# A graph network's second layer: edge tiles multiplied as three products of rounded parts

**Trace summary.** One profiled execution on the slowest core, in us unless ns is written; L12 is line 12 of the kernel. 1 busy time (PEld: TensorE's weight loads), 2 busy tenths in 40 slices (PEclk: granted clock), 3 DMA queues, 4 the chain that ended last, 5 costly groups with the idle time before them and its releaser, 6 DMA issues.

```text
span 2974.4 us, 98088 instructions
## 1 busy us (share of the span) xinstructions
PE 2844.4 (96%) x21004; PEld 2637.9 (89%) x21005; DVE 2663.2 (90%) x9089; ACT 2724.4 (92%) x8134; POOL 1056.7 (36%) x1057
## 2 busy tenths in 40 slices
PE   2999999999999799999999999999899999999999
PEld 1888888888888799999999999999799999999998
DVE  4999999999998699999999999999588888888888
ACT  2999999999998699999999999999699999999999
POOL 3222222222220444444444344430444444444441
PEclk7999999999999899999999999999899999999999
DMA  3888888888887798888888888887799999999998
GB/s 85 244 259 263 257 258 261 259 258 260 259 254 225 211 273 271 266 273 269 268 272 271 268 269 272 270 267 242 220 305 304 306 307 305 303 298 309 305 304 281
DMA packets 575461, 792.38 MB, mean 266 GB/s; under 512 B 56759, under 2 KB 347058, under 8 KB 575346
## 3 DMA queue, kind: packets, MB, share of 16 engines
q1 hardware_dynamic: 534218, 675.06, 74.1%
q0 software_dynamic: 40928, 115.88, 13.1%
q10 hardware_dynamic: 200, 0.20, 0.0%
HBM read 469.96 MB, written 320.96 MB: 266 GB/s over the span
## 4 chain that ended last, share of the span: by engine, by line
PE 70%; SPq 9%; ACT 8%; issue 5%; DMA 5%; DVE 3%; ACTq 0%; POOL 0%; DVEq 0%; POOLq 0%
PE ps_z L834 18%; PE ps_z L843 13%; PE ps_z L815 12%; PE ps_m L843 9%; PE ps_z L811 7%; PE ps_t L794 5%; ACT n_hT L947 4%; DMA rows_in<-z 3%; PE ps_t L781 3%; ACT z_sq L977 3%; SPq L581 3%; SPq L504 3%; SPq L582 2%; PE ps_m L794 1%; PE ps_m L792 1%
## 5 line engine op out<-in xcount | busy, mean ns | idle before, releaser
L947 ACT ACTIVATE n_hT<-ps_t,shift_c,scale_c 128x256 f32<-128x256 f32 x1564 | 835.0, 566 | 79.7 <-PE ps_t L794 79.2
L843 PE MATMUL ps_z<-wT,n_hT 128*128 128x128 f32 (+1 forms) x4692 | 826.4, 312 | 3.0 <-ACT n_hT L947 1.6
L843 PEld LDWEIGHTS ps_z<-wT,n_hT 128*128 128x128 f32 x4692 | 679.6, 192 | 56.6 <-ACT n_hT L947 10.9
L815 PE MATMUL ps_z<-win,sel 96*128 96x256 f32 (+1 forms) x3128 | 672.7, 337 | 0.0
L679 POOL DMA_INDIRECT edge_rows<-z,idx_ring x330 | 500.1, 1515 | 205.2 <-POOL idx_ring L674 141.5
L1271 DVE TENSOR_TENSOR acc_sq<-acc_sq,z_sq 128x512 f32<-128x512 f32 (+1 forms) x782 | 530.4, 678 | 11.4 <-ACT z_sq L970 10.6
L968 ACT ACTIVATE z_sb<-ps_z 128x512 f32<-128x512 f32 (+1 forms) x782 | 472.1, 604 | 54.9 <-PE ps_z L843 29.1
L815 PEld LDWEIGHTS ps_z<-win,sel 96*128 96x128 f32 x3128 | 471.1, 190 | 24.1
L970 ACT ACTIVATE z_sq<-ps_z 128x512 f32<-128x512 f32 (+1 forms) x782 | 472.7, 604 | 0.0
L794 PE MATMUL ps_t<-ident_r,rows_in 128*128 128x128 f32 x3128 | 406.5, 253 | 40.6 <-DMA rows_in<-z 40.3
L834 PE MATMUL ps_z<-w_hi,n_hT_hi 128*128 128x256 f32 x1564 | 444.7, 284 | 0.0
(11 more groups left out here) (173 smaller groups left out, 5366.9 us busy)
## 6 DMA issues: line engine op xcount, KB each, us to landing
z<-z_sb SPq DMA_DIRECT2D x390, 512.0 KB
rows_in<-z SPq DMA_DIRECT2D x390, 512.0 KB
win<-y SPq DMA_DIRECT2D x782, 96.4 KB, 2.9
y<-y_sb SPq DMA_DIRECT2D x196, 257.0 KB, 4.1
x_sb<-in_x SPq DMA_DIRECT2D x195, 256.0 KB, 3.2
x_sb<-in_x POOLq DMA_DIRECT2D x195, 256.0 KB
out_dram<-z_sb SPq DMA_DIRECT2D x195, 256.0 KB
win<-y SPq DMA_DIRECT2D x391, 48.4 KB, 5.4
```

Source lines behind the costliest of these rows:

```text
L815: pe.matmul(ps[0:q, j * W:(j + 1) * W], sel[0:k, v, j, 0:q], win[0:k, u, 0:W], start=(j == 0), stop=False, skip_group_check=True)
L843: mm = pe.matmul(ps[0:q, j * W:(j + 1) * W], hT, wT[:, 2 * l + (kind == "n"), c, 0:W], start=(kind == "e" and j == 0 and c == 0), stop=(j ...
L947: ins = act.activation(r.hT_sb[:, v, c, :, 0:q], a, ACT.Relu, bias=shift_c[:, l - 1, c:c + 1], scale=scale_c[:, l - 1, c:c + 1], accum_out ...
```

**Starting point.**

| what | value |
|---|---|
| median of three runs | 2969.69 us (2964.27 to 2971.05) |
| the profiled execution | 2976.19 us, span 2974.4 us |
| TensorE busy | 2844.4 us (96%) |
| VectorE busy | 2663.2 us (90%) |
| ScalarE busy | 2724.4 us (92%) |
| GpSimd busy | 1056.7 us (36%) |
| mean DMA rate | 266 GB/s |

**Computes.**

```python
def _mean_agg(x, src, dst, n):
    msg_sum = jax.ops.segment_sum(x[src], dst, num_segments=n)
    cnt = jax.ops.segment_sum(jnp.ones((src.shape[0], 1), x.dtype), dst, num_segments=n)
    return msg_sum / jnp.maximum(cnt, 1.0)
def _sage_conv(x, src, dst, Wl, bl, Wr):
    agg = _mean_agg(x, src, dst, x.shape[0])
    return agg @ Wl.T + bl + x @ Wr.T
...
h = _sage_conv(h, src, dst, Wl0, bl0, Wr0)
h = jax.nn.relu(_batch_norm(h, gamma0, beta0))
h = _sage_conv(h, src, dst, Wl1, bl1, Wr1)
h = jax.nn.relu(_batch_norm(h, gamma1, beta1))
h = _sage_conv(h, src, dst, Wl2, bl2, Wr2)
return jax.nn.log_softmax(h, axis=-1)
...
h = jnp.maximum(_layernorm(x, axis=-1), 0.0)
x = x + gnn(h)
```

**Patch.** The edge pair's product in the second layer takes the three-product form that the nodes have. ScalarE evicts each half of the transposed pair twice, once into `e_hT_hi` (float32r, so rounded) and once into `e_hT` (fp32). VectorE subtracts the first from the second into `e_hT_lo`. The ring of `e_hT_hi` has three slots, that of `e_hT_lo` one.

```diff
-        parts_of = {k: [sb(f"{k}_hT_{part}", [P, slots, 2, 2, P], F32R) for part in ("hi", "lo")] for k, slots in (("e", 1), ("n", R))}
+        parts_of = {k: [sb(f"{k}_hT_{part}", [P, slots, 2, 2, P], F32R) for part, slots in (("hi", R), ("lo", 1 if k == "e" else R))] for k in "en"}
...
-                        if SPLIT[l] and kind == "n":
+                        if SPLIT[l]:
                             pe.wait_ge(r.parts, i + 1)
                             hi, lo = r.hT_parts
-                            side, p = 1, v % hi.shape[1]
+                            side = int(kind == "n")
                             for j in range(2):
                                 for c in range(CH[l]):
                                     for h, wt in ((hi, w_hi), (lo, w_hi), (hi, w_lo)):
-                                        mm = pe.matmul(ps[0:q, j * W:(j + 1) * W], h[:, p, c, j, 0:q], wt[:, side, c, 0:W],
-                                                       start=False,
+                                        mm = pe.matmul(ps[0:q, j * W:(j + 1) * W], h[:, v % h.shape[1], c, j, 0:q], wt[:, side, c, 0:W],
+                                                       start=(kind == "e" and j == 0 and c == 0 and h is hi and wt is w_hi),
                                                        stop=(j == 1 and c == CH[l] - 1 and wt is w_lo), skip_group_check=True)
...
                         act.wait_ge(r.turned, i + 1)
-                        after(act, r.parts if SPLIT[l] and kind == "n" else r.prod, i, R)
+                        after(act, r.parts if SPLIT[l] else r.prod, i, R)
+                        if SPLIT[l] and kind == "e":
+                            after(act, r.prod, i, R)
+                            for c in range(CH[l]):
+                                act.activation(r.hT_parts[0][:, v, c, :, :], r.turns[0][:, 2 * c * P:2 * (c + 1) * P].rearrange("p (j n) -> p j n", j=2),
+                                               ACT.Relu, bias=shift_c[:, l - 1, c:c + 1], scale=scale_c[:, l - 1, c:c + 1])
...
                     def lower(i, u, t, v, w):
 
                         q = filled(i) if kind == "n" else P
-                        p = v % hi.shape[1]
-                        dve.wait_ge(s_hT_hi[kind], i + 1)
-                        dve.tensor_tensor(lo[:, p, :, :, 0:q], r.hT_sb[:, v, :, :, 0:q], hi[:, p, :, :, 0:q].bitcast(F32),
+                        if kind == "e":
+                            dve.wait_ge(r.hT, i + 1)
+                            after(dve, r.prod, i, 1)
+                        else:
+                            dve.wait_ge(s_hT_hi[kind], i + 1)
+                        dve.tensor_tensor(lo[:, v % lo.shape[1], :, :, 0:q], r.hT_sb[:, v, :, :, 0:q], hi[:, v, :, :, 0:q].bitcast(F32),
                                           ALU.subtract).then_inc(r.parts, 1)
...
-                                [(-1, STORE[1] - 1, message_sums)],
+                                [(1, STORE[1] + 3, lower), (-1, STORE[1] - 1, message_sums)],
```

More of the change, by code:

```diff
@@ L1214, in upper @@
                         q = filled(i) if kind == "n" else P
-                        p = v % hi.shape[1]
                         dve.wait_ge(r.hT, i + 1)
-                        after(dve, r.prod, i, hi.shape[1])
-                        dve.tensor_copy(hi[:, p, :, :, 0:q], r.hT_sb[:, v, :, :, 0:q]).then_inc(s_hT_hi[kind], 1)
+                        after(dve, r.prod, i, R)
+                        dve.tensor_copy(hi[:, v, :, :, 0:q], r.hT_sb[:, v, :, :, 0:q]).then_inc(s_hT_hi[kind], 1)
                     def lower(i, u, t, v, w):
                         q = filled(i) if kind == "n" else P
-                        p = v % hi.shape[1]
-                        dve.wait_ge(s_hT_hi[kind], i + 1)
-                        dve.tensor_tensor(lo[:, p, :, :, 0:q], r.hT_sb[:, v, :, :, 0:q], hi[:, p, :, :, 0:q].bitcast(F32),
+                        if kind == "e":
[4 more added lines that the diff above has]
+                        dve.tensor_tensor(lo[:, v % lo.shape[1], :, :, 0:q], r.hT_sb[:, v, :, :, 0:q], hi[:, v, :, :, 0:q].bitcast(F32),
                                           ALU.subtract).then_inc(r.parts, 1)
```

**Effect.** Faster: a run takes 0.82% less time than it did.

The kernel after takes 2946.32 us (median of four runs, 2942.16 to 2947.04), before 2969.0 us: ratio 0.9918, 95% interval 0.9904 to 0.9932. It is 23 us faster, where 27 us slower was forecast. The profiled run has a span of 2945.3 us.

What follows compares the result with a forecast made beforehand. The prediction took ScalarE to bound the second layer after the change: 11.37 us per period against 11.11 us, 0.26 us more, 98 times, adds 25 us for 2995 us. It predicted 2996 us, range 2973 to 3026 us.

Steps and rivals of the forecast that it cites:

- TensorE sets the pace before: Second layer before the change: TensorE busy throughout both stretches at full clock, so it paces the layer, 11.11 us per period.
- the bound passes from TensorE to ScalarE: Second layer after the change: ScalarE at 11.37 us per period becomes the limit, above TensorE's 10.93 us.
- TensorE's saving: Edge pair's product, second layer: twelve rounded matmuls replace eight fp32 ones, about 0.18 us less per period.
- ScalarE's need: Second layer, per period: 10.33 us busy plus 1.04 us for the pair's second eviction, 11.37 us.
- The other term: ScalarE's busy time per period in the second layer before the added eviction, 10.33 us.
- the way to a shorter time: Second layer: the doubled eviction fits, TensorE stays the bound, 18 us saved, 2952 us; faster by over 0.2% had chance 0.09.
- A packed ScalarE overlaps its instructions a little more: ScalarE in the second layer: overlap takes some off the 0.26 us period growth, left against VectorE's delays; no size given.
- The same for VectorE: Second layer, per period: VectorE's 10.38 us plus a 0.68 us subtraction make 11.06 us, above TensorE's new need.
- the added work takes some of the gain back: Second layer: second eviction (1.04 us) and subtraction (0.68 us) put ScalarE and VectorE above TensorE's new 10.93 us per period.

**Why the prediction was wrong.**

**The cause of the outcome.** TensorE paced the second layer, and the edge pair's product became shorter on it: eight fp32 matmul instructions gave way to twelve of rounded parts, 0.12 us apart. With that part alone, and neither the second eviction nor the subtraction, the kernel took 2939.82 us against 2968.45 us, the whole gain and more; the complete change takes 2946.32 us. The period of four blocks and one pair went from 11.18 us to 10.92 us in the mean, 98 times. The added work on ScalarE and VectorE alone, with the product left in fp32, took 2967.72 us against 2968.45 us: nothing. With both parts together ScalarE sets the pace, at 10.93 us per period, which is still less than the 11.18 us of before.

**Right: TensorE sets the pace before.** It was busy in all of both stretches, the added work alone cost nothing, and with TensorE's part alone the period fell to 10.89 us.

**Right: the bound passes from TensorE to ScalarE.** It does, if only by 0.03 us per period: TensorE alone allows 10.893 us, ScalarE 10.926 us. In the kernel after, ScalarE's records end 10.93 us apart from period to period throughout; TensorE goes at 10.89 us at first and at 10.93 us later. Two more activations per pair lengthened the period by 0.91 us, their full price.

**Mis-sized: TensorE's saving.** The forecast had 0.18 us per period, from weight loads: eight of them end 1.61 us after the first starts, and twelve rounded matmuls take 1.44 us (the difference is 0.17). The loads run ahead of the matmuls that follow, so their end is not the end of the product. From the pair's first matmul to the next window matmul, the transposes between them the same, it was 2.02 us before and is 1.74 us after: 0.28 us. The mean periods say 0.29 us (11.18 against 10.89 with TensorE's part alone). The forecast's own period, 11.11 us, came from counting 18 pairs in 200 us, too coarse for differences of this size; from start to start over 71 pairs it is 11.18.

**The step that failed: ScalarE's need, "That makes 11.37 us, more than today's whole period."** It is 10.93 us, less than the 11.18 us of the old period, and with that the sign of the forecast turns: 98 x (11.18 - 10.93) = 25 us shorter, where 25 us longer had been summed. Both terms of the 11.37 us added up recorded durations. An activation of 128x256 was recorded at 0.57 to 0.58 us in the kernel before, but a queued one starts 0.45 us after it. So the second eviction of a pair costs about 0.90 us (start to start in the trace after; 0.89 us by the step from two to four further activations per pair), not 1.04. The other term, 10.33 us for all the rest, is then 10.93 - 0.90 = 10.03 us: it held the last 0.1 us or so of the instructions that had no queued successor, and that tail costs nothing once the next one is queued. The forecast did see the way to a shorter time, overlap that closes up so that the doubled eviction fits, and gave it 2952 us but a small chance. "A packed ScalarE overlaps its instructions a little more" was taken as a correction to the sum, when it was 0.44 us in 11.37, more than the 0.26 us that decided the sign. That way was itself right only in part, as it had TensorE stay the bound. Its 2952 us lies near the measured 2946.32 us because two errors offset each other in part: TensorE's saving was set too low (0.18 for 0.29 us), and what ScalarE takes back of it was left out.

On the overlap the Trainium skill says as much: "ScalarE: Activation LUTs", section "What ACT_TABLE_LOAD costs", has back-to-back ACTIVATEs overlap by about 93 ns; here it is about 0.12 us (0.57 recorded, 0.45 apart), and the measurement decides. "Perfetto Trace Analysis", section "Optimizing Scalar/DVE Operations", in the Trainium skill, says that the profiled latency includes a write acknowledgement that overlaps with the next instruction; the records here agree, 0.12 us of overlap on ScalarE and 0.08 us on VectorE.

**The same for VectorE.** Its subtraction is recorded at 0.68 us, and the forecast added that to 10.38 us to reach 11.06, above TensorE's need. In the trace after, a queued one is followed 0.60 us later:

```profile
1307.97 0.68 DVE L1278 TENSOR_TENSOR acc_sq<-acc_sq,z_sq 128x512 f32<-128x512 f32 x1
1308.69 0.43 DVE L1222 CAST n_hT_hi<-n_hT 128x512 fp32r<-128x512 f32 x1
...
1310.49 0.68 DVE L1278 TENSOR_TENSOR acc_sq<-acc_sq,z_sq 128x512 f32<-128x512 f32 x1
1311.09 0.68 DVE L1232 TENSOR_TENSOR e_hT_lo<-e_hT,e_hT_hi 128x512 fp32r<-128x512 f32 x1
1311.70 0.68 DVE L1266 TENSOR_TENSOR acc_y<-acc_y,y_sb 128x512 f32<-128x512 f32 x1
```

Once in each period VectorE waits a little: in the first two lines the next instruction comes after 0.72 us in place of 0.60. Without that wait its period is 10.92 - 0.12 = 10.80 us (an estimate from this trace), so VectorE needs less than the 10.89 us of TensorE and the 10.93 us of ScalarE, and not 11.06.

**Right in kind: the added work takes some of the gain back.** With ScalarE and VectorE relieved, the second layer's stretch was 1096.4 us, with them loaded 1101.0. That 4.6 us is what the added work costs. By the forecast's sums it would have been 98 x (11.37 - 10.93) = 43 us, where 10.93 was its figure for TensorE's need. Both engines were relieved in that one run, but the periods tell them apart: VectorE's 10.80 us would fit under TensorE's 10.89, ScalarE's 10.93 does not.

**What to carry to other kernels.**

That the bound passes to a second engine does not say that the kernel gets slower. What counts is whether the second engine's need lies above or below the old period, here 10.93 us against 11.18. Take that need from the distances between instructions that are queued behind each other, and not from busy time or mean durations: by those it was 11.37 us, and the sign of the outcome hung on it. Price the added instruction the same way, by the distance to its queued successor (0.45 us, not 0.52 or 0.58). Where the engine is never idle, the distance between the ends of records many periods apart gives its need; the starts can run ahead of it. And once an engine is this full, the next addition costs its full price: two more activations per pair, about 0.90 us of ScalarE, took the kernel from 2946.32 to 3028.78 us.

**What the runs showed of the hardware that was not expected.**

Recorded durations on ScalarE grow with its backlog. The mean of the node evictions of 128x256, in groups by form over 1200 to 1400 us, was 571 ns before, 1349 ns after the change (shown above) and this with two more activations per pair:

```profile
L956 ACT ACTIVATE n_hT<-ps_t,shift_c,scale_c 128x256 f32<-128x256 f32 x137 | 151.0, 1765 | 0.0
```

All the while the next instruction starts 0.45 us after such an eviction. The growth can be followed: over the first 20 full periods the starts kept to TensorE's 10.89 us and the ends to ScalarE's 10.93 us, and the record of two evictions grew from 1.04 to 1.80 us; once TensorE, too, went at 10.93 us, it grew no further (1.81 us near 2000 us). The difference of the two paces, 20 x (10.927 - 10.889) = 0.76 us, is the growth. Even the reading of the accumulator, 209 ns before, is recorded at 989 ns after the change. A mean duration that doubles with nothing else changed therefore says that the engine has a queue, not that its work has become slower.

GpSimd shows something alike: its copies of indices went from a mean of 537 ns to 1096 ns and its busy time from 1056.7 to 1243.4 us with the same 1057 instructions, while the run with TensorE's part alone has 1055.6 us and the one with the evictions and the subtraction alone 1147.6 us. It follows the added work of ScalarE or VectorE; no run tells how. GpSimd still waits for the edge transposes in each period (51.8 us in 200), so it is not what paces the layer.

An fp32 product of 128x128 by 128x256 is two instructions whose starts are 0.216 us apart on the mean (1.73 us for eight: the 1.44 us of the twelve and the 0.29 us by which the period of TensorE's part alone is shorter). So three rounded matmuls at 0.12 us, 0.36 us, beat one fp32 product at 0.43 us by a sixth.
